# Mixer with fewer transfers, experts readied in the attention without GpSimd's additions, scattered tokens normalised by ScalarE

### What does this kernel compute?

```python
x = x + gcn(layernorm(x), adj, W)             # D^-1/2 A D^-1/2 H W, relu
x = x + slice_attention(layernorm(x)[None])   # 8 heads, 64 slices, below
x = x + graph_attention(layernorm(x), h0, a, temp, adj)
x = x + routed_mlp(layernorm(x)[None])        # 64 segments of 64 tokens, 16 experts

# slice_attention: sw = softmax over slices of every token and head
st = einsum('bhnc,bhng->bhgc', fx, sw) / (sw.sum(2) + 1e-05)[..., None]
ot = hydra(st)                                # the mixer: convolution, two scans, gate, norm
out = einsum('bhgc,bhng->bhnc', ot, sw) @ out_w.T + out_b   # scattered back to the tokens

# graph_attention: e = leaky_relu(x @ a[:F] + (x @ a[F:]).T) under the mask adj > 0
U = softmax(e); feat = soft_threshold(mix of U @ x, x, x * rowsum); out = mix of U @ feat, feat, h0

# routed_mlp
h = relu(flat @ Wi.T + bi)
for l in range(2):
    h = relu(h @ Ws[l].T + bs[l] + h @ Wr[l, e].T + br[l, e] + h)   # e: the segment's expert
out = h @ Wo.T + bo
```

### What does the change do?

In the mixer four of the sixteen turned tiles (the pairs 2 to 5 of the order) stay where the scatter reads them and are not stored; only the other four of the first eight tiles are loaded back, at the mixer's start. The ring's buffers are dealt out anew, and `core.wc` has its last use at the ninth tile. The tokens go to DRAM in the layout of SBUF (`x_kept`); 12 tiles come back in the mixer, once the words under them are free, and 20 at the start of the scatter. One reciprocal is cut in two, its second half behind the decays.

In the scatter ScalarE normalises, as scale and shift; VectorE inverts the roots and makes the shift ahead of the next group's addition.

In the attention the second group is normalised too, and tile 1's weights are loaded; the experts' ring starts at tile 2. The output bias is added by VectorE, tile by tile, in place, in the experts; GpSimd adds nothing any more. The sums kept from the attention move from the mask's words to `h0T`.

```diff
-            sp.dma_start(natural(core.x_dram), core.x[:, :, :]).then_inc(x_stored, 16)
+            sp.dma_start(core.x_kept, core.x[:, :, :]).then_inc(x_stored, 16)
...
+STAYING = range(2, 6)
+STORE_SLOT = {i: slot for i, slot in zip([k for k in range(PAIRS) if k not in STAYING], (0, 1, 2, 3, 0, 1, 2, 3, 1, 2, 3, 1))}
+STORE_USES = {i: sum(STORE_SLOT[k] == STORE_SLOT[i] for k in STORE_SLOT if k <= i) for i in STORE_SLOT}
+SLOT_USES = [max(STORE_USES[i] for i in STORE_SLOT if STORE_SLOT[i] == slot) for slot in range(SW_RING)]
+
...
+            for g in range(2):
+
+                sp.dma_start(core.first_swT[:, 1 - g, 0:4:2, :, :].rearrange("p t k n -> p t (k n)"),
+                             core.swT_dram[4 * g:4 * g + 4:2].rearrange("t p n -> p t n")).then_inc(core.first_in[g], 16)
...
+                if i in STAYING:
+                    continue
                 sp.wait_ge(swT_ready, i + 1)
-                sp.dma_start(core.swT_dram[2 * PAIR_ORDER[i] + 1], swT[i % SW_RING]).then_inc(swT_stored[i % SW_RING], 16)
...
+                slot = STORE_SLOT[i]
+                sp.dma_start(core.swT_dram[2 * PAIR_ORDER[i] + 1], swT[slot]).then_inc(swT_stored[slot], 16)
             for k in range(SW_RING):
-                sp.wait_ge(swT_stored[k], 16 * len(range(k, PAIRS, SW_RING)))
+                sp.wait_ge(swT_stored[k], 16 * SLOT_USES[k])
...
+
+            pool.wait_ge(by_tensor, XC_USED)
+            pool.dma_start(core.x[:, 0:BACK_FIRST, :], core.x_kept[:, 0:BACK_FIRST, :]).then_inc(core.x_back[0], 16)
             pool.wait_ge(by_vector, Z_INVERTED)
             nc.gpsimd.tensor_tensor(z, z, z_e, ALU.mult).then_inc(z_gated, 1)
-            pool.wait_ge(by_vector, Y_READY)
-            for k in range(2):
-                pool.dma_start(core.x[:, 16 * k:16 * k + 16, :], natural(core.x_dram)[:, 16 * k:16 * k + 16, :]).then_inc(core.x_back[k], 16)
...
-            nc.vector.reciprocal(z_e, z_e).then_inc(by_vector, 1)
+            nc.vector.reciprocal(z_e[:, 0:DI // 2], z_e[:, 0:DI // 2])
...
             nc.vector.tensor_tensor(decay, decay, bcast_row(cb[:, :], H), ALU.mult).then_inc(by_vector, 1)
+            nc.vector.reciprocal(z_e[:, DI // 2:DI], z_e[:, DI // 2:DI]).then_inc(by_vector, 1)
```

```diff
+                    if n in STAYING:
+                        g, c = divmod(PAIR_ORDER[n], 2)
+                        kept = core.first_swT[:, 1 - g, 2 * c + 1, :, :].rearrange("p k n -> p (k n)")
+                    else:
+                        kept = swT[STORE_SLOT[n]]
+                        if STORE_USES[n] > 1:
+                            act.wait_ge(swT_stored[STORE_SLOT[n]], 16 * (STORE_USES[n] - 1))
                     act.wait_ge(turned, n + 1)
-                    nc.scalar.activation(swT[n % SW_RING], turn_ps[:, n % 2, :], ACT.Copy).then_inc(swT_ready, 1)
+                    nc.scalar.activation(kept, turn_ps[:, n % 2, :], ACT.Copy).then_inc(swT_ready, 1)
...
+            pool.dma_start(core.x[:, BACK_FIRST:NT, :], core.x_kept[:, BACK_FIRST:NT, :]).then_inc(core.x_back[1], 16)
...
+            def normalise(g):
+                act.wait_ge(by_vector, 2 * g + 1)
+                act.wait_ge(saved[g % 2], 16 * (g // 2 + 1))
+                for t in range(4 * g, 4 * g + 4):
+                    ins = nc.scalar.activation(core.x[:, t, :], core.x[:, t, :], ACT.Identity, scale=rstd[:, t:t + 1], bias=shift[:, t:t + 1])
+                ins.then_inc(normed, 1)
...
             for k in range(NB + 1):
+                if k >= 1:
+                    normalise(k - 1)
...
+                if 4 * g in (0, BACK_FIRST):
+                    dve.wait_ge(core.x_back[1 if g else 0], 16)
...
-            def normalise(g):
+            def invert(g):
                 tiles = slice(4 * g, 4 * g + 4)
                 dve.wait_ge(rooted, g + 1)
                 own(nc.vector.reciprocal(rstd[:, tiles], root[:, tiles]))
-                dve.wait_ge(saved[g % 2], 16 * (g // 2 + 1))
-                dve.wait_ge(counted, g + 1)
-                for t in range(4 * g, 4 * g + 4):
-                    ins = nc.vector.tensor_scalar(core.x[:, t, :], core.x[:, t, :], mv[:, t, 0:1], rstd[:, t:t + 1],
-                                                  ALU.subtract, ALU.mult)
-                ins.then_inc(normed, 1)
+                nc.vector.scalar_tensor_tensor(out=shift[:, tiles], in0=mv[:, tiles, 0], scalar=-1.0, in1=rstd[:, tiles],
+                                               op0=ALU.mult, op1=ALU.mult).then_inc(by_vector, 1)
...
             for k in range(NB + 1):
+                if k >= 1:
+                    invert(k - 1)
                 if k < NB:
                     add(k)
                 if k >= 1:
-                    normalise(k - 1)
                     products(k - 1)
```

```diff
-            sp.wait_ge(z_ready, LAST_HALF + BIASED_TILES + 8)
-            for g in range(2):
-                expert = sp.value_load(core.route[0:1, g:g + 1], min_val=0, max_val=NE - 1)
...
+            for t in range(PICKED_FIRST):
+                sp.wait_ge(z_ready, LAST_HALF + (FRONT_TILES + 8, SECOND_TILES + 4)[t])
+                for g in range(2):
+                    expert = sp.value_load(core.route[0:1, 2 * t + g:2 * t + g + 1], min_val=0, max_val=NE - 1)
+                    sp.dma_start(core.picked_first[t][:, g, :, :],
+                                 core.w_both[:, :, bass.ds(expert, 1), :].rearrange("p l a w -> p (l a) w")).then_inc(core.picked_in[PICK_RING - PICKED_FIRST + t], 16)
...
+                if n == ROOT_SECOND:
+                    act.wait_ge(counted, 2 * U)
+                    nc.scalar.activation(core.root[:, U:2 * U], core.mv[:, U:2 * U, 1], ACT.Sqrt, bias=core.eps[:, 0:1]).then_inc(rooted, 1)
...
+                if n == NORM_SECOND:
+                    dve.wait_ge(rooted, 2)
+                    own(nc.vector.reciprocal(core.rstd[:, U:2 * U], core.root[:, U:2 * U]))
+                    for q in range(U):
+                        ins = nc.vector.tensor_scalar(core.xn_second[:, q, :], core.x[:, U + q, :], core.mv[:, U + q, 0:1],
+                                                      core.rstd[:, U + q:U + q + 1], ALU.subtract, ALU.mult)
                     ins.then_inc(core.normed, 1)
...
-    core.xn_first = spare[:, BIASED_TILES, :].rearrange("p (q f) -> p q f", q=U)
-    core.xnT_first = spare[:, BIASED_TILES + 1, :]
-    core.picked_first = spare[:, BIASED_TILES + 4:BIASED_TILES + 8, :].rearrange("p (s l) w -> p s l w", s=2)
-    core.x_biased = spare[:, BIASED_TILES:BIASED_TILES + 8, :].rearrange("p g (q f) -> p g q f", q=U)
-    core.acc_kept = spare[:, KEPT_TILES:KEPT_TILES + 4, :]
-    core.acc_turned = spare[:, KEPT_TILES + 4:KEPT_TILES + 8, :]
+    core.xn_first = spare[:, FRONT_TILES, :].rearrange("p (q f) -> p q f", q=U)
+    core.xnT_first = spare[:, FRONT_TILES + 1, :]
+    core.xn_second = spare[:, FRONT_TILES + 2, :].rearrange("p (q f) -> p q f", q=U)
+    core.picked_first = [spare[:, lo:lo + 4, :].rearrange("p (s l) w -> p s l w", s=2) for lo in (FRONT_TILES + 4, SECOND_TILES)]
+    core.acc_turned = spare[:, SECOND_TILES + 4:SECOND_TILES + 8, :]
...
+    acc_kept = h0T[:, :, :, :].rearrange("p b k c -> p (b k) c")
...
-            def add_bias(g):
-                nc.gpsimd.tensor_tensor(core.x_biased[:, g, :, :], core.x[:, U * g:U * g + U, :], bcast_row(core.b_out, U), ALU.add).then_inc(biased, 1)
-
-            half = groups // 2
-            for g in range(half):
-                add_bias(g)
...
-            for t in range(1, NT):
-                slot = (t - 1) % RING
-                if t == RING:
-
-                    sp.wait_ge(layer_done[0], 1)
-                if t > RING:
+            for t in range(PICKED_FIRST, NT):
+                slot = (t - PICKED_FIRST) % RING
+                if RING <= t < RING + PICKED_FIRST:
+
+                    sp.wait_ge(layer_done[0], t - RING + 1)
+                if t >= RING + PICKED_FIRST:
 
                     sp.wait_ge(layer_done[1], t - RING + 1)
...
-            nc.scalar.activation(core.acc_kept[:, 0:2, :], psum[:, 0:2, :], ACT.Copy).then_inc(acc_copied, 1)
+            nc.scalar.activation(acc_kept[:, 0:2, :], psum[:, 0:2, :], ACT.Copy).then_inc(acc_copied, 1)
...
-                if g > 1:
+                if g > 2:
...
-                dve.wait_ge(biased, g + 1)
-                nc.vector.tensor_tensor(res[:, g % 2, :, :], out_ps[:, :, :], core.x_biased[:, g, :, :], ALU.add).then_inc(res_ready, 1)
...
-                if t % U == 0 and t // U + 1 < groups:
+                if t % U == 0 and 1 < t // U + 1 < groups:
                     normalise(t // U + 1)
...
+                if 2 <= t < NT + 2:
+
+                    own(nc.vector.tensor_tensor(core.x[:, t - 2, :], core.x[:, t - 2, :], core.b_out, ALU.add))
...
-                    ins = tr(turn_ps[:, q, :], xn[:, q, :], core.ident[:, :])
+                    ins = tr(turn_ps[:, q, :], xn[:, q, :] if g > 1 else core.xn_second[:, q, :], core.ident[:, :])
...
```

(40 more changed lines are left out.)

26 lines of the change are left out of this document (6 added, 20 removed).

### What did one profiled run look like?

One profiled execution on the slowest core, in us unless ns is written; L12 is line 12 of the kernel. 1 busy time (PEld: TensorE's weight loads), 2 busy tenths in 40 slices (PEclk: granted clock), 3 DMA queues, 4 the chain that ended last, 5 costly groups with the idle time before them and its releaser, 6 DMA issues. The chain is left out here.

```text
span 1139.5 us, 12041 instructions
## 1 busy us (share of the span) xinstructions
PE 1005.9 (88%) x3980; PEld 506.1 (44%) x3980; DVE 779.0 (68%) x1209; ACT 572.7 (50%) x1024; POOL 40.3 (4%) x54
## 2 busy tenths in 40 slices
PE   1788889999689885759999999899999999989997
PEld 1333333444366665723444443334444444446564
DVE  4333444444699553889989899898876699957632
ACT  3444333222589541365555554546655666536564
POOL 0000000000000020100000000000000020010100
PEclk9999999999899987879999999999999999999999
DMA  8999999996443487400000000000000899347885
GB/s 280 419 421 420 419 418 420 416 385 240 134 154 114 154 278 238 163 15 0 1 1 1 1 1 1 0 1 1 1 1 1 303 184 210 109 148 294 293 303 183
DMA packets 80286, 202.85 MB, mean 178 GB/s; under 512 B 7077, under 2 KB 25413, under 8 KB 72038
## 3 DMA queue, kind: packets, MB, share of 16 engines
q1 hardware_dynamic: 73926, 186.28, 43.5%
q0 software_dynamic: 6304, 15.86, 6.3%
HBM read 141.30 MB, written 18.87 MB: 141 GB/s over the span
## 5 line engine op out<-in xcount | busy, mean ns | idle before, releaser
L1740 PE MATMUL late_psum<-att_z,keep_x 128*128 128x512 f32 x1024 | 455.6, 600 | 15.2 <-DVE att_z L1543 10.3
L1517 ACT ACTIVATE att_z<-rows_r_rows,attn_token 128x2048 f32<-128x2048 f32 x127 | 265.8, 2095 | 195.0 <-PE late_psum L1740 195.0
L1543 DVE SCALAR_TENSOR_TENSOR att_z<-att_z,attn_token,masked_mask 128x2048 f32<-128x2048 f32 x127 | 297.0, 2345 | 43.5 <-ACT att_z L1517 42.3
L1740 PEld LDWEIGHTS late_psum<-att_z,keep_x 128*128 128x128 f32 x1024 | 191.4, 191 | 260.2 <-issue 230.0
L484 PE MATMUL gcn_acc<-gcnp_cols,gcnp_y 128*128 128x512 f32 x480 | 216.4, 608 | 43.8 <-DMA gcnp_cols<-in_adjT 24.3
L484 PEld LDWEIGHTS gcn_acc<-gcnp_cols,gcnp_y 128*128 128x128 f32 x480 | 91.3, 194 | 168.3 <-issue 163.3
L361 ACT ACTIVATE gcnp_rows<-gcnp_rows 128x1344 f32<-128x1344 f32 (+7 forms) x56 | 75.8, 1353 | 148.0 <-DMA gcnp_rows<-in_adj 147.6
L427 DVE TENSOR_SCALAR masked_mask<-gcnp_cols 128x2048 uint8<-128x2048 f32 x64 | 77.1, 1222 | 21.1 <-DMA gcnp_cols<-in_adjT 21.0
L1552 DVE TENSOR_SCALAR att_lower<-att_z,attn_token 128x2048 uint8<-128x2048 f32 x64 | 82.2, 1286 | 6.5
L1990 ACT ACTIVATE mlp_hT<-late_psum,masked_mask 128x64 f32<-128x64 f32 x256 | 56.2, 329 | 38.3 <-PE late_psum L2124 38.0
L2035 DVE COPY mlp_rows<-late_psum 128x256 f32<-128x256 f32 x64 | 26.7, 422 | 53.4 <-PE late_psum L2115 53.1
(11 more groups left out here) (323 smaller groups left out, 861.9 us busy)
## 6 DMA issues: line engine op xcount, KB each, us to landing
gcnp_cols<-in_adjT SPq DMA_DIRECT2D x64, 1024.0 KB, 10.5
mlp_picked<-masked_mask SPq DMA_DIRECT2D x62, 512.0 KB, 3.5
masked_mask<-in_L_ffn_WrT SPq DMA_DIRECT2D x2, 4096.0 KB, 18.4
masked_mask<-masked_mask POOLq DMA_DIRECT2D x2, 4096.0 KB, 39.8
gcnp_rows<-in_adj SPq DMA_DIRECT2D x12, 672.0 KB, 8.6
gcnp_rows<-in_adj SPq DMA_DIRECT2D x8, 928.0 KB, 9.9
gcnp_rows<-in_adj SPq DMA_DIRECT2D x8, 800.0 KB, 11.0
scat_swT<-swT_scratch SPq DMA_DIRECT2D x12, 512.0 KB, 4.7
```

The costliest lines, as they stand in the source:

```text
L1517: nc.scalar.activation(z[:, n % RING, :], core.r_rows[:, half * HALF:(half + 1) * HALF], ACT.Relu, scale=core.token[:, j, LOW:LOW + 1], bi ...
L1543: nc.vector.scalar_tensor_tensor(out=zn, in0=zn, scalar=core.token[:, j, HIGH:HIGH + 1], in1=core.mask[:, j, half * HALF:(half + 1) * HALF ...
L1740: last = nc.tensor.matmul(core.psum[:, ACC_BANKS[p][half][k], :], core.x[:, j, :], z[:, n % RING, k * BANK:(k + 1) * BANK], start=j == 0, ...
```

### How long did it take before?

| | before |
|---|---|
| median of 3 runs | 1143.56 us (1142.73 to 1143.75) |
| the profiled execution | 1141.55 us, span 1139.5 us |
| TensorE busy | 1005.9 us, 88% |
| VectorE busy | 779.0 us, 68% |
| ScalarE busy | 572.7 us, 50% |
| GpSimd busy | 40.3 us, 4% |
| granted TensorE clock, mean | 0.969 |

### What happened to the run time?

New time over old: 0.9931, so faster.

| | before | after |
|---|---|---|
| median | 1143.74 us (6 runs) | 1135.51 us (6 runs, 1133.48 to 1139.16) |
| ratio to before | | 0.9931, 95% interval 0.9916 to 0.9945 |
| the profiled execution | 1141.55 us, span 1139.5 us | 1133.48 us, span 1131.7 us |
| TensorE, VectorE busy | 1005.9, 779.0 us | 1004.3, 776.8 us |
| ScalarE, GpSimd busy | 572.7, 40.3 us | 584.4, 29.6 us |

A forecast was written before the change was run, and what follows sets the result against it. The prediction took stores to bound the mixer's end, VectorE the scatter, and VectorE's normalisation and TensorE's weight wait the experts' start. It summed 6.5 + 5 + 3.5 = 15 us saved, giving 1128.5 us, range 1121 to 1136.5 us.

The forecast's parts named there:

- The mixer, forecast 6.5 us: Mixer's end: without the waits for stores the compute chain sets the end, factor at about 429 to 431 us; 6.5 us.
- The scatter, forecast 5 us: Scatter: normalising on ScalarE beside the next group's addition saves about 0.9 us in seven groups, less one tail; 5 us.
- The experts, forecast 3.5 us: Experts' start: second group's normalisation and tile 1's weight load move into the attention, winning back TensorE's idle time; 3.5 us.
- The rival, slower by ScalarE's waits for the stores in every group: Scatter and experts: normalisation waits for stores of x, bias additions delay row copies; about 1150 us, chance of slower 0.03.

### Why was the prediction right on the direction, and why only half of the forecast gain came?

The main cause of the 8.2 us (ratio 0.9931, 0.9916 to 0.9945) is the mixer's end, as forecast: its last step no longer waits for a store that reads its buffer. That wait was 8.12 us and is none now, and the mixer went from 48.07 to 43.43 us: 4.64 of the 5.9 us that the changed stages gained in the two profiles. With the old mixer put back under the new scatter and experts, the wait was there again (10.66 us), the mixer took 48.44 us, and the kernel took 1139.59 us against 1142.03 us for before beside it, a difference that its interval does not tell from none. Two kernels with the new mixer, run beside it, took 1135.18 us (all the tokens reloaded inside the mixer) and 1132.27 us (the row copies moved on ScalarE). The traces of kernels with the unchanged new mixer give it 42.41, 43.31, 43.43, 43.71 and once 47.80 us, of which 5 us went at the lower clock.

The forecast was 1128.5 us with 1121 to 1136.5 us as the range, and the median of 1135.51 us lies 1 us inside its end. That it does is partly luck: of the 7.8 us between the two profiles 1.94 us lie ahead of every changed instruction, and 5.9 us are the changed stages, where 15 us were forecast.

**The mixer, forecast 6.5 us, measured 4.64 us.** The mechanism was right, a size was off. The sum took it that, with the store out of the way, the compute chain would end where it did before or up to 2 us sooner, with the factor written at 429 to 431 us in place of 437.0 us: 38 to 40 us after the stage's first product. It was written after 42.9 us, before after 46.3 us, because the chain had become 2.6 us longer. As far as the gated rows it was as long as before (28.1 us, before 28.3 us). Then ScalarE waited 4.45 us for a store to free a buffer (before 1.75 us), a turn of TensorE waited for ScalarE, and the output product behind it started after 32.4 us in place of 29.9 us. The product took 6.93 us at the lower clock both before and after; in the run with the old mixer the same 32 products took 3.79 us at the higher one. So the mixer is still bound by stores, earlier in its chain. Another 1.3 us came from behind the factor: the scatter's first instruction follows it by 0.55 us, before by 1.82 us. How much of its gain each part of the change brings (four stores fewer, the buffers dealt out anew, the half reload early, the cut reciprocal) was not tried part by part; moving the late reload back into the mixer cost it 2.31 us in one profile.

**The scatter, forecast 5 us, measured -0.55 us.** This is the step that failed: that ScalarE's normalisation would run beside the next group's addition, so that 0.9 us would go from each of seven groups, less one tail. The first addition came 2.0 us sooner in the stage, the first three gaps between additions became 3.65 us longer, the last four 3.06 us shorter, and the tail behind the last addition 2.0 us longer.
- A settled group did cost 0.86 us less (5.91 us in place of 6.77 us), near the forecast 0.9 us, but not for its reason, and that is luck. VectorE's own work in a group fell from 5.70 to 4.78 us, yet the groups in which VectorE alone set the pace had taken 5.72 us, no more than now. What went are the groups of 7.81 us, every second one in the middle of the stage before, in which TensorE's scatter took 5.36 us in place of 3.73 us. And ScalarE does not begin with the normalisation. When VectorE's dot products end, ScalarE first makes the diagonals (1.28 us) and copies a row (0.57 us), and then normalises (1.64 us, where VectorE took 1.11 us); from the diagonals' start that is 3.33 us. Only then can VectorE's next dot products run, 2.55 us, and the next diagonals follow 0.03 us later. That is the 5.91 us; in it VectorE waits 1.16 us for ScalarE.
- The normalisation overwrites what is being stored. The first store was issued at 437.51 us and ScalarE was let go at 444.86 us, after 5.93 us of idleness; the second gap grew by 3.46 us, of which 2.0 us only use up what the earlier first addition had won. Before, 5.69 us lay between the addition and its normalisation, filled with the next addition. Given a ring of four buffers of their own for the sums, the second gap fell from 9.25 to 4.65 us and the scatter to 61.51 us, with the settled group still at 5.91 us. With the row copies moved alone, the diagonals came every 5.43 us in the last three groups, and in two groups before them the normalisation waited 0.35 and 0.21 us for a store; with ring and copies together, they came every 5.43 us from the third group on. So the place of the row copy sets the settled group, and the stores hold a group where they land late.
- The last group has no work beside it: from the last addition to the maximum went 11.65 us in place of 9.65 us, where the sum had left about 1.3 us for it. With the row copies moved it was 10.23 us.

Why the stores were late was first put down to the reload behind the barrier, and that theory fell: with the reload in the mixer ScalarE still waited 5.05 us. In eight traces the first store landed 11.5 to 11.6 us after the scatter's start in the three kernels without that reload, and 12.5 to 13.2 us in the five with it, though it was issued anywhere from 5.2 to 7.9 us after the start. Each time it landed within 0.8 us of the last of the four loads of weights that the stage issues as it begins. So the reload adds some 0.9 to 1.7 us to the landing, and an earlier addition only waits longer for its store. The Trainium skill, in "DMA: Bandwidth & Descriptors", section "Issuing engines are not separate DMA queues", says that transfers started by different engines run on the same 16 DMA engines and interleave. The trace agrees as far as it goes: the stores are issued by GpSimd, the loads by SyncE, and the DMA share is 0.97 where the first store is under way (441 to 446 us). No run took the loads away, so that they are the cause is argued, not shown.

The move to ScalarE was not worthless. With VectorE normalising again under the new mixer the scatter took 68.32 us, 3.29 us more, and the kernel 1137.42 us. In that profile the new mixer made the scatter 3.84 us longer than before, and the move pays for most of that. Under the old mixer, whose rows the forecast was made from, the move was worth 0.76 us (63.72 us with ScalarE, 64.48 us with VectorE, one profile each), not 5 us.

**The experts, forecast 3.5 us, measured 1.69 us.** The start was right: tile 1's product no longer waits for weights, the second group's normalisation is gone from the stage, and 2.8 us are won by the first four tiles, 3.3 us by the 28th. The end was missed. The last tile's two loads of 512 KB were issued 3.6 us sooner in the stage, as TensorE freed their buffer sooner, but took 4.4 and 5.0 us to land where they had taken 3.2 and 3.1 us before, just in time; TensorE waited 1.76 us. In the last 1.5 us before they landed the DMA moved 18 GB/s. Why they came in late is open; six of the seven traces with the new experts show such a wait at the last tile, 0.85 to 2.08 us. The forecast counted TensorE's idle time at the start, of which the table shows 2.3 us in the stage's first 9 us (the rest of the 3.5 us has no row), and did not ask whether the transfers could follow to the end. The bias additions on VectorE take 0.28 us each, and its row copies wait for them at times (5.9 us in 17 waits). It does not reach TensorE: from 9.6 us into the stage to the end, its products wait 3.6 us for row copies after and 3.7 us before, its weight loads 12.1 and 12.4 us.

**The rival, slower by ScalarE's waits for the stores in every group,** was right about the wait and wrong about its reach: it is long in the first group alone; after that it hides behind ScalarE's other work.

### What carries over to other kernels?

A step moved to another engine joins that engine's order: write down what the other engine does between the event that frees the step and the step itself, and add it to the loop, before counting the step's time as won. Where a step overwrites data under way to DRAM, the store's landing is part of the loop, and an earlier start of the step does not bring it forward; with a few buffers of its own the step need not wait for it. A gain at the start of a stage that streams weights is kept only as far as the transfers follow to its end. Count times from the start of their stage: the mixer's gated rows are ready 2.1 us earlier on the profile's clock (416.96 against 419.10 us) and 0.2 us earlier in the mixer.

### What did the runs show of the hardware?

- In these traces a longer wait of TensorE goes with a lower granted clock behind it. The 32 passes of a scatter took 5.36 us before when TensorE had idled 2.77 us ahead of the diagonals' products, and 3.73 us after, when it had idled 1.22 us. The windows of before and of after (stretch, length, busy us of TensorE, its weight loads, VectorE, ScalarE and GpSimd, granted clock, DMA share, GB/s):

```profile
470.46:473.10 2.64, 2.64 (x16) 2.64 (x15) 2.57 (x7) 0.00 (x0) 0.00 (x0) 0.58 0.51 192
473.10:475.82 2.72, 2.72 (x20) 2.72 (x20) 0.74 (x1) 1.76 (x5) 0.00 (x0) 0.78 0.00 0
```

```profile
470.00:473.80 3.80, 3.77 (x33) 3.54 (x31) 2.65 (x5) 1.37 (x5) 0.00 (x0) 1.00 0.79 272
```

  No run held the idle time or the clock fixed. The same 32 products of the mixer took 6.93 us in seven of the eight traces and 3.79 us in one.
- Four normalisations of 128x128 took 3.67 us on VectorE while GpSimd added, and 1.12 us in the attention without it. The Trainium skill, in "SBUF — State Buffer", section "Who interferes with whom", says that VectorE and GpSimd share a pair of ports, held for a whole instruction, and names this operation among those that can want it. The two rows agree with it; no run was made for it alone.
- ScalarE's normalisation of one 128x128 tile came every 0.41 us (1.64 us for four), VectorE's every 0.28 us (1.11 us).
